# A recommendation tower on one core: another order of the work behind the lookups

## The edit

The calls at the end of three engines' lists are put in another order, and some of the useless work is left out. VectorE takes `turn(1)` ahead of `layer3(0)`. ScalarE and TensorE empty and turn blocks earlier, and a tile's `back`, `layer1` and `layer2` stand between gram rounds. `keep_busy` follows rounds 0 to 2 and the turning of block 7; before, it followed rounds 0 to 6. A second `keep_warm(WAIT_WARM)` stands before gram round 14. The constants are unchanged.

```diff
--- before.py
+++ after.py
@@ -270,9 +270,12 @@
                                                accum_out=y_all[:, t:t + 1]).then_inc(y_ready, 1)
 
             dve.wait_ge(biases_in, 16 * 3)
-            for t in range(LAST):
-                turn(t)
-                layer3(t)
+            turn(0)
+            turn(1)
+            layer3(0)
+            layer3(1)
+            turn(2)
+            layer3(2)
             for n in range(1, BLOCK, 2):
                 dve.wait_ge(last_blocks_up, n + 1)
                 nc.vector.tensor_copy(*last_block(n)).then_inc(dve_last_blocks, 1)
@@ -365,20 +368,23 @@
                                          ).then_inc(h1_ready, 1)
 
             act.wait_ge(biases_in, 16 * 3)
+            empty_block(7)
             pack(0)
             back(0)
-            empty_block(EARLY)
+            empty_block(8)
             layer1(0)
-            for t in range(1, LAST):
-                r = TILE_ROUNDS * (t + 1)
-                empty_block(r)
-                pack(t)
-                empty_block(r + 1)
-                back(t)
-                layer1(t)
-                empty_block(r + 2)
-                if t < LAST - 1:
-                    empty_block(r + 3)
+            empty_block(9)
+            pack(1)
+            back(1)
+            empty_block(10)
+            layer1(1)
+            empty_block(11)
+            pack(2)
+            empty_block(12)
+            back(2)
+            layer1(2)
+            empty_block(13)
+            empty_block(14)
             for n in range(0, BLOCK, 2):
                 act.wait_ge(last_blocks_up, n + 1)
                 nc.scalar.copy(*last_block(n)).then_inc(act_last_blocks, 1)
@@ -505,28 +511,40 @@
             pe.wait_ge(dense_placed, 1)
             pe.wait_ge(gram_blank, 1)
             pe.wait_ge(weights_in, 16 * (K1 + 1))
-            for r in range(EARLY):
+            for r in range(TILE_ROUNDS - 1):
                 gram_round(r)
                 keep_busy()
+            gram_round(3)
+            turn_block(7)
+            keep_busy()
+            gram_round(4)
+            turn_block(8)
             back(0)
+            gram_round(5)
             layer1(0)
-            turn_block(EARLY)
+            gram_round(6)
+            turn_block(9)
+            gram_round(7)
             layer2(0)
-            gram_round(EARLY)
-            for t in range(1, LAST):
-                r = TILE_ROUNDS * (t + 1)
-                turn_block(r)
-                gram_round(r)
-                turn_block(r + 1)
-                back(t)
-                gram_round(r + 1)
-                layer1(t)
-                turn_block(r + 2)
-                layer2(t)
-                gram_round(r + 2)
-                if t < LAST - 1:
-                    turn_block(r + 3)
-                    gram_round(r + 3)
+            gram_round(8)
+            turn_block(10)
+            back(1)
+            gram_round(9)
+            layer1(1)
+            gram_round(10)
+            turn_block(11)
+            layer2(1)
+            gram_round(11)
+            turn_block(12)
+            back(2)
+            gram_round(12)
+            layer1(2)
+            turn_block(13)
+            layer2(2)
+            gram_round(13)
+            turn_block(14)
+            keep_warm(WAIT_WARM)
+            gram_round(14)
 
 
             keep_warm(WAIT_WARM)
```

## What the kernel has to compute

```python
e = jnp.stack([tbl_0[ids[:, 0]], ..., tbl_25[ids[:, 25]]], axis=1)     # 512 x 26 x 128
combined = jnp.concatenate([e, r_dense_x[:, None, :]], axis=1)         # 512 x 27 x 128
interact = jnp.einsum('bfd,bgd->bfg', combined, combined)
z = interact[:, _TRIU_I, _TRIU_J]                                      # 351 pairs
h = jnp.concatenate([z, r_dense_x], axis=1)                            # 512 x 479
h = jnp.maximum(h @ W_top1 + b_top1, 0.0)                              # 512
h = jnp.maximum(h @ W_top2 + b_top2, 0.0)                              # 256
y = h @ W_top3
```

## Where the time went without the edit

| | before |
|---|---|
| median of 3 runs | 113.01 us (112.82 to 117.24) |
| profiled execution | 112.36 us, span 110.5 us |
| TensorE matmul busy | 96.8 us (88%) |
| GpSimd busy | 68.2 us (62%) |
| VectorE, ScalarE busy | 52.7 us, 53.2 us (48% each) |

### One profiled run, no edit

One profiled execution on the slowest core, in us unless ns is written; L12 is line 12 of the kernel. 1 busy time (PEld: TensorE's weight loads), 2 busy tenths in 40 slices (PEclk: granted clock), 3 DMA queues, 4 the chain that ended last, 5 costly groups with the idle time before them and its releaser, 6 DMA issues.

```text
span 110.5 us, 3337 instructions
## 1 busy us (share of the span) xinstructions
PE 96.8 (88%) x1460; PEld 75.4 (68%) x1460; DVE 52.7 (48%) x114; ACT 53.2 (48%) x84; POOL 68.2 (62%) x70
## 2 busy tenths in 40 slices
PE   4859989999799999997899579597999689999991
PEld 4746657887587887873556249485897468988880
DVE  3199979989999889920023000035003230036321
ACT  4084998789859789854002010415332370512320
POOL 2087778778788777776777767777777763000000
PEclk9999999999999999999999999999999999999999
DMA  2899785989999798112222221221212122000000
GB/s 62 234 353 300 238 297 175 255 296 315 236 269 360 263 316 250 53 52 52 49 64 64 50 53 47 64 59 49 53 47 76 49 53 53 0 0 6 0 0 1
DMA packets 6670, 14.40 MB, mean 130 GB/s; under 512 B 1920, under 2 KB 2176, under 8 KB 6656
## 3 DMA queue, kind: packets, MB, share of 16 engines
q1 hardware_dynamic: 4464, 9.74, 27.0%
q0 software_dynamic: 2048, 4.20, 14.4%
q10 hardware_dynamic: 144, 0.26, 1.1%
HBM read 14.19 MB, written 0.00 MB: 128 GB/s over the span
## 4 chain that ended last, share of the span: by engine, by line
PE 63%; POOL 13%; DMA 8%; ACT 6%; issue 6%; DVE 2%; DVEq 0%
POOL emb L204 13%; PE gram_ps L448 12%; PE gram_ps L414 8%; PE gram_ps L424 8%; PE back_ps L496 7%; PE block_ps L439 6%; PE mlp_ps L490 5%; DMA emb<-table_rows,rows_at 5%; DMA ids_sb<-ids 4%; PE back_ps L480 4%; PE mlp_ps L480 4%; ACT feats_t L327 3%; PE gram_ps L562 2%; PE mlp_ps L477 2%; PE mlp_ps L571 2%
## 5 line engine op out<-in xcount | busy, mean ns | idle before, releaser
L204 POOL DMA_INDIRECT emb<-table_rows,rows_at x64 | 67.6, 1056 | 23.2 <-issue 19.2
L225 DVE TENSOR_SCALAR onehot<-hot_ids_all,row_of 128x512 fp32r<-128x512 int32 x70 | 28.8, 479 | 0.2 <-DMA hot_ids_all<-hot_ids 0.2
L414 PE MATMUL gram_ps<-onehot,table_hi 128*128 128x512 f32 x80 | 22.8, 405 | 2.1 <-DVE onehot L225 1.6
L424 PE MATMUL gram_ps<-onehot,table_lo 128*128 128x512 f32 x80 | 21.8, 395 | 0.3
L448 PEld LDWEIGHTS gram_ps<-feats_t 128*27 128x27 f32 x1024 | 11.1, 104 | 11.2 <-issue 5.9
L414 PEld LDWEIGHTS gram_ps<-onehot,table_hi 128*128 128x128 f32 x80 | 14.3, 188 | 6.3 <-ACT table_hi L330 1.9
L424 PEld LDWEIGHTS gram_ps<-onehot,table_lo 128*128 128x128 f32 x80 | 14.6, 188 | 4.6 <-DVE table_lo L233 1.5
L448 PE MATMUL gram_ps<-feats_t 128*27 128x27 f32 x1024 | 13.4, 192 | 3.5 <-ACT feats_t L327 2.3
L267 DVE TENSOR_TENSOR h<-mlp_ps,b_sb 128x256 f32<-128x256 f32 x3 | 1.3, 424 | 31.8 <-PE mlp_ps L490 31.8
L323 ACT COPY feats_t<-gram_ps 128x512 f32<-128x512 f32 x10 | 12.1, 1213 | 6.5 <-PE gram_ps L424 6.5
L327 ACT COPY feats_t<-block_ps 128x512 f32<-128x512 f32 x15 | 9.1, 604 | 11.4 <-PE block_ps L439 11.3
(11 more groups left out here) (66 smaller groups left out, 78.8 us busy)
## 6 DMA issues: line engine op xcount, KB each, us to landing
table<-tbl SPq DMA_DIRECT2D x9, 512.0 KB, 4.2
hot_ids_all<-hot_ids SPq DMA_DIRECT2D x9, 256.0 KB, 5.2
emb<-table_rows,rows_at POOLq DMA_INDIRECT x64, 3.1
w_sb<-w SPq DMA_DIRECT2D x4, 256.0 KB, 5.1
table<-tbl SPq DMA_DIRECT2D x2, 256.0 KB, 4.8
w_sb<-w SPq DMA_DIRECT2D x1, 512.0 KB, 4.9
hot_ids_all<-hot_ids ACTq DMA_DIRECT2D x1, 256.0 KB, 4.5
dense_sb<-dense SPq DMA_DIRECT2D x1, 256.0 KB, 6.8
```

What stands on the lines that cost most here:

```text
L204: nc.gpsimd.indirect_dma_start(emb[:, k, :], None, table_rows, bass.IndirectOffsetOnAxis(ap=rows_at[:, k:k + 1], axis=0),).then_inc(rows_i ...
L225: nc.vector.tensor_scalar(onehot[v][:, c, :], hot_ids_all[:, j, :], row_of[:, c:c + 1], None, ALU.is_equal).then_inc(dve_onehots, 1)
L414: nc.tensor.matmul(look_ps[v], table_hi[v][:, c, :], onehot[v][:, c, :], start=(c == 0), stop=False)
L424: last = nc.tensor.matmul(look_ps[v], table_lo[v][:, c, :], onehot[v][:, c, :], start=False, stop=(c == LOOKS - 1))
```

## Measured

Faster: a run takes 3.3% less time than it did.

| | before | after |
|---|---|---|
| median | 112.91 us (112.70 to 117.24, 4 runs) | 109.38 us (108.23 to 111.76, 4 runs) |
| ratio after / before | | 0.967, 95% interval 0.961 to 0.974 |
| profiled execution | 112.36 us, span 110.5 us | 111.76 us, span 110.0 us |

A forecast was written before the change was run, and what follows sets the result against it. TensorE was taken as the bound behind the lookups: 99.8 - 3.15 - 4.1 + 1.03 + 2.5 = 96.1 us for the last transposes, 3.7 earlier; 113.0 - 3.7 gives 109.3, taken as 108.9 for hidden stalls, range 107.2 to 110.6 us.

The forecast's parts named there:

- The sum: TensorE's time of the last transposes: 99.8 - 3.15 - 4.1 + 1.03 + 2.5 = 96.1 us, 3.7 us earlier than before.
- TensorE, not the gathers, is the bound: Behind the lookups TensorE sets the time; 5 to 6 us lie between what the gathers allow and what it reaches.
- the wait of some tenths: At the turning of block 12, TensorE may wait some tenths of a us for its gathered rows.
- the 2 us forecast: The last transposes, at 96.1 us, would still come about 2 us behind the last gather.
- The waits on ScalarE, 4.1 us, would go: Behind 62 us, TensorE's waits before gram rounds (2.3), layer two (1.2) and layer one (0.6) should mostly go.
- One new wait, 2.2 us: TensorE idles about 2.2 us at `back(2)`, one turning behind gram round 11, for VectorE transposes and ScalarE's pack.
- The further 0.3 us for the eviction of block 12: 0.3 us more on TensorE beside the new idle time at `back(2)`, making 2.5 us added.
- Three useless products out, 3.15 us: On TensorE, seven useless products become four, at 1.05 us each, saving 3.15 us.
- The other mis-sized term: The new order of TensorE's calls: 4.1 us of waits go, 2.5 and 1.03 us are added, 0.6 us net.
- a second set of warm transposes: One more set of warm transposes on TensorE adds 1.03 us.
- only 0.4 us: Part of TensorE's short instruction stalls should hide in the new wait at `back(2)`, taking 109.3 to 108.9 us.
- The clock as the way to the other side: Clock falls in gaps or new wait; last 11 us take 4 more, ending at 113; within 2% 0.12, slower 0.03.

The follow-up runs named there:

- the second trace: The changed kernel run again with no edit, on a chip where times spread by several us: median 111.79 us, lowest 107.65, the profiled execution being the one of 107.65.

## Afterwards

### Why the prediction came out

The time forecast, 108.9 us (107.2 to 110.6), against the measured 109.38: the time held, and TensorE as the bound held. But two terms of the sum were mis-sized, in opposite directions, and they made up for each other only in part. In what follows "the stretch" is the time from the start of the first gram round to the start of the last four transposes. The sum took 3.7 us out of it; it shrank by 4.9 us in one trace of the changed kernel (48.92 to 44.05 us) and by 5.3 in another (to 43.65 us), while the median of the whole kernel fell by 3.5. That the time came out so close is partly luck.

**The main cause** of the 3.3% is the new order, not the useless products taken out. With the seven useless products of before put into the new order, and two more inside its one idle time so that the clock stays up, the stretch is 44.90 us, against 48.92 us before: 4.0 us with nothing removed. That kernel took 0.958 of the time before (interval 0.949 to 0.968), no more than the changed kernel's 0.967. TensorE's listed idle time in its stretch is 0.5 us; before it was 5.8 us, 4.1 of it waits for ScalarE. Without the two in the idle time the clock fell there and the stretch was 46.15 us. The two parts of the change overlap, so their shares depend on which is taken first: with the order first it is worth 4.0 us and the removal 1.4; with the removal first, and the four that stay spread evenly in the old order, the removal is worth 2.8 us (48.92 to 46.13) and the order 2.5 (to 43.65).

**TensorE, not the gathers, is the bound: held.** In both traces of the changed kernel TensorE waits for no gather behind the lookups; the wait of some tenths that was forecast for the turning of block 12 did not come. It is near the edge, though, nearer than the 2 us forecast: in the second trace the last gather was issued at 91.83 us and gathers there took 2.6 us or more, so that it landed at 94.4 us at the earliest, with the last transposes at 94.88 us. With useless work put into the remaining wait, the last transpose waited 0.61 us for its rows.

**The waits on ScalarE, 4.1 us, would go: held.** The list of TensorE's waits behind the lookups has none of them any more. A turning or a gram round now stands between a block's transposes and their use.

**One new wait, 2.2 us: held.** `back(2)` stands one turning behind gram round 11, and three VectorE transposes and a pack must come between; it was 2.07 and 2.26 us in the two traces. The further 0.3 us for the eviction of block 12 was at most 0.24 us on the weight loads.

**Three useless products out, 3.15 us: this step failed.** They take 1.05 us each, but in the new order their price is not that. With the clock up they cost 1.38 us (44.90 against 43.52 us); other pairs of traces, less the falls of the clock, give 1.2 to 2.2 us. Part of their time is time that TensorE else stands idle on issue in the gram rounds, which are 64 matmuls of 27 columns each, with as many weight loads, in 0.74 us or somewhat more. The idle time on issue was 0 with seven useless products in the new order and 0.4 to 0.9 us with four; in the old order it was 1.7 us with seven and 2.0 to 2.6 us with four. In the pair 44.90 and 43.52 us the idle time on issue accounts for 0.7 of the 1.8 us by which the price falls short of 3.15; the rest was not traced to a cause.

**Where TensorE stands idle on issue.** Every such idle time listed in the stretch, over the eight traces, lies at one of three places in TensorE's list: behind matmul 138, 266, and 393 or 394 from the first gram round, whatever the order of the calls. They are 128 matmuls apart, each with its weight load, so 256 instructions. Where TensorE came from one place to the next in 1.8 to 3.5 us of work, it mostly stood idle then and went on 3.5 to 4.1 us after it had left the place before; with three useless products between the second and the third place the work took over 5 us and there was no idle time. A useless product placed where TensorE would else be ahead of this pace is paid for in part by idle time that goes; elsewhere it costs what it takes.

**The other mis-sized term is the order.** The sum gave it 0.6 us: 4.1 us of waits that go, less 2.5 us for the new wait, less 1.03 us for a second set of warm transposes. It was worth 4.0 us. The list of TensorE's waits before has 1.7 us of idle time on issue, at 54 and 61 us, for which the forecast took off only 0.4 us, since some of it should hide in the new wait. It does not lie there; it is gone in the kernel with the new order and seven useless products. With it the sum for the order is 4.1 + 1.7 - 1.0 (warm transposes) - 2.4 (the new wait, 1.88 us of it filled) = 2.4 us. Most of the other 1.6 us is overlap that each wait destroyed beside its own length. A turning that stands straight ahead of a wait has its full 0.60 to 0.66 us to itself; one with ready work behind it gives way to that work after 0.43 to 0.50 us in most cases. Counted from start to start, less the listed waits, the eight turnings and three `back`s of the stretch took 6.4 us before and 5.2 us in that kernel.

For the changed kernel itself the books nearly close: 48.92 - 3.15 (useless products) - 5.8 (all idle time of before in the stretch) + 3.15 (idle time of the second trace: 2.26 on the pack, 0.57 and 0.32 on issue) + 1.03 (warm transposes) = 44.2 us, against 43.65 measured.

**The clock as the way to the other side: it happened, and was smaller.** The prediction had it fall in the gaps left by the useless products or at the new wait, and cost 4 us. It fell behind the new wait in one of two traces of the changed kernel, to 0.50, the 1.2 GHz level, for some 3.4 us, and cost 1.35 us (6.33 us against 4.98 us for the same work). In its tail no fall was seen. The other three executions of the first measurement had a mean granted clock of 0.984 each, which is what one such fall in a span of 107 us gives (an estimate: half of 3.4 us is 1.6% of it); where it lay in them is not known. By the Trainium skill, "TensorE: Matmul & The Clock Gate", Part 1, the slower state is the default, activity releases it, and where a program stands in the chip's own observation differs from run to run; the traces agree, with the fall behind 2.07 us of idle time in one and none behind 2.26 us in the other. The same thing costs more in the old order: with the three useless products behind rounds 4 to 6 left out there and nothing else changed, TensorE idled 2.05 us on issue, the clock was low for 7 us and 3.0 us were lost, so that the stretch grew to 49.49 us; the one execution of four with the clock up took 109.98 us, 2.2 us less than the fastest of the kernel before. With the four that remain spread behind rounds 0, 2, 4 and 6 the clock stayed up, the stretch was 46.13 us and the kernel took 0.981 of the time before (interval 0.974 to 0.989). So the useless products could be thinned out because of where the rest stand, and the new order, which puts turnings and layers between gram rounds, does that too.

**What stays open.** Each stretch comes from one trace, and two traces of the changed kernel differ by 1 us once the fall of the clock is taken off (42.7 and 43.65 us), so the shares above hold to about 1 us. The start of the gram rounds differed by several us between traces (50.6 to 56.2 us), with lookups whose code is the same; whether that is why the median fell by less than the stretch, four executions do not tell. That the idle time on issue is the fetching of instructions is likely and not isolated: the places 256 instructions apart speak for it, and so does the core's instruction queue, which in the traces with idle time moved one packet of 0.02 MB every 3.5 to 4.5 us there, but no run moved the places or the transfers.

### What to carry to other kernels

Price a filler by the run without it, not by its duration: here 3.15 us of useless matmuls cost 1.4 us in one order and 2.8 us in the other. A wait costs more than its listed length, since the work ahead of it no longer overlaps what follows. Do not let stretches of very short instructions follow each other; put long ones, useful if there are any, between. Where an engine must wait for a chain over two others, count that chain (here turn 1.6 us and pack 0.8 us) and place that much other work ahead of it; if none is left, useless work costs nothing in the wait and keeps the clock.

### What the runs showed of the hardware

- Three gram rounds in a row (192 matmuls of 27 columns with their weight loads) left TensorE idle for 2.05 us on issue within the third; two in a row left 0.67, 0.77 and 1.11 us; in the kernel before, with a useless product of 1.05 us behind every round, 0.28 and 1.36 us. All of these lie behind matmul 138, 266 or 394 from the first gram round, 128 matmuls and as many weight loads apart. By the Trainium skill, "Runtime: NRT & Kernel Launch", section "Instruction fetch mechanics", each engine's sequencer fetches its own next instructions by DMA, and this is mostly hidden; if this idle time is that, it is not hidden here, and the measurement decides.
- The granted clock fell behind idle times of 2.05, 2.07 and 2.27 us on TensorE in three traces and did not behind 2.26 us in a fourth; behind 1.36 us it did not either. Once low, it stayed low for 3.4 us in two of these traces, with TensorE busy, and for about 7 us in the third, with one idle time of 0.57 us in it.
- A gather that landed late among the lookups put 3.6 us of idle time and a second stretch at the lower clock into the first trace of the changed kernel.
